# Second attention of a two-layer network: who issues the transfers of the rows of maxima

## The chip, the cores and the metric

One core of one Trainium2 chip runs the whole program. The time is that of the device for one execution, in microseconds (us), as the median of several runs. Before the change it is 4022.78 us, the median of 3 runs (4019.52 to 4030.75).

## What is computed

Two layers on x of shape (4, 2048, 256). Each normalizes x and adds two branches to it: the first layer a gated recurrence and an attention over 4 chosen heads of 64, the second a causal attention over 16 heads of 16 and a feed-forward branch. The change lies in the second layer's attention alone:

```
Q, K, V = xn @ W_q + b_q, xn @ W_k + b_k, xn @ W_v + b_v      (B, S, 256), split into 16 heads of 16
scores = einsum('bhid,bhjd->bhij', Qh, Kh) / sqrt(16)
scores = scores * causal - 1e10 * (1 - causal)
attn = softmax(scores, axis=-1)
vals = einsum('bhij,bhjd->bhid', attn, Vh)
return vals @ W_o + b_o
```

with B = 4 and S = 2048.

## The kernel before

The function `attend1` works through 16 units one after the other. A unit is one batch and four heads (G1 = 4), over all 2048 positions; the queries are cut into four blocks, 0 to 3, of 512. The tiles of a unit are `qs` and `ks` (queries and keys, each number split into parts, in 48 of every 64 rows) and `v`. There are two sets of them: units with an even number use `first_qs`, `first_ks`, `first_v`, those with an odd number `attend_qs`, `attend_ks`, `attend_v`.

**Two streams on TensorE.** The softmax needs each query's maximum before its exponentials are made. So the kernel forms the scores twice:

- Products for the maxima (L1627, into `item_ps`, 72 "pairs" in a unit, two in a group). VectorE reduces them (L1760) to `part`. When a block's are done it forms the negative maxima `peak` (L1784), TensorE transposes them (L1638) beside a later pair, and VectorE copies them out as `row` (L1764, the CAST). Four small DMA transfers (one for each head, 2 KB, from four rows of `row` into one row of `qs`, number 48 of a half of 64) then put them under the queries, where a row of ones in `ks` makes TensorE subtract the maximum within the score product.
- The 36 "groups" of the unit (L1661, scores transposed, 128 keys by up to 512 queries, four heads each), then the exponentials on ScalarE (L1710, into `probs`), then the products with the values (L1677, `pv`), one group later.

Groups 0 to 2 belong to block 0, 3 to 9 to block 1, 10 to 20 to block 2, 21 to 35 to block 3. In the last three groups of a block (0 to 2, 7 to 9, 18 to 20, 33 to 35) tiles on the diagonal must be masked: GpSimd does it on `probs` with an affine select (L1742), 4, 8 and 4 masks in the three groups, 64 in a unit. The product of such a group with the values waits for all of its masks (`masked`).

The pairs run 44 ahead of the groups (`LEAD`), that is 22 groups. So the rows of maxima are ready at these groups, and needed at the first group of their block, where TensorE waits for `row_in`:

| row of block | ready at group | needed at group |
|---|---|---|
| 2 of this unit | 0 | 10 |
| 3 of this unit | 15 | 21 |
| 0 of the next unit | 18 | 0 of the next |
| 1 of the next unit | 25 | 3 of the next |

**SyncE** issues all DMA transfers of this stage from one queue, in the order in which they are written. At the start of a unit, when the last group of the unit before is through (`pv_done`), it issues the load of the next unit (`load_unit`, L1460 and L1461): six transfers of 256 KB for `qs`, six for `ks`, and one of 1 MB for `v`. Then, group by group, it waits for `item_read` and issues either the four transfers of a row ("peak", L1600) or the store of a finished block ("turn", L1605, 128 KB); once in a unit also a load for the last stage (L1803 to L1805).

Both streams, and the things that ride with a pair, are given to each engine by the same generator:

```python
for _, t, n, rides in pairs_at(at, g):
    for kind, q, s in rides:
        e.wait_ge(item_read, number(t, n) + 1)
```

`item_read` is counted up by VectorE for every pair that it has read. `hold(e, passed)` adds one to a semaphore that nobody waits for; it stands between a wait and what follows. The first and the last units are written out, those between run in a loop of two units (`pipelined`).

Of the kernel before, what the change touches and what calls it, by code (L numbers as in the profile page):

```python
# [11 lines left out]
F32 = mybir.dt.float32  # L12
# [7 lines left out]
BLOCK = 512  # L20
S = BLOCK // P
# [5 lines left out]
G1 = 4  # L27
# [21 lines left out]
def pipelined(e, n, unroll, body, ahead=1, behind=1):  # L49

    last = n // unroll - 1

    def edge(current):
        def at(d):
            t = current + d
            return Step(t // unroll, t % unroll, unroll) if 0 <= t < n else None
        body(at)

    for t in range(-ahead, unroll + behind):
        edge(t)
    with e.Fori(1, last) as i:
        for k in range(behind, unroll + behind):
            body(lambda d: Step(i, k + d, unroll))
    for t in range(last * unroll + behind, n + behind):
        edge(t)
# [13 lines left out]
def wait(e, sem, value):  # L81

    if isinstance(value, int) and value <= 0:
        return
    e.wait_ge(sem, value)


def hold(e, passed):


    e.sem_inc(passed, 1)
# [23 lines left out]
def at_step(view, index):  # L115

    return view[bass.ds(index, 1)].squeeze(0) if not isinstance(index, int) else view[index]
# [1333 lines left out]
def load_unit(e, t, qs, ks, v, parts1, v1, arrived, v_arrived):  # L1451


    half = P // 2
    parts_v = parts1.rearrange("a r b (g u w d) n -> (b g) a r w d u n", g=H1 // G1, u=G1 // 2, w=2)
    for r, (tile, order) in enumerate(((qs, Q_PARTS), (ks, K_PARTS))):
        for n, a in enumerate(order):
            for w in range(2):
                first = w * half + n * DH1
                e.dma_start(tile[first:first + DH1].bitcast(F32), at_step(parts_v, t)[a, r, w]).then_inc(arrived, 16)  # L1460
    e.dma_start(v[:], at_step(v1, t)).then_inc(v_arrived, 16)  # L1461


def attend1(nc, parts1, v1, o1, ident, pick, later, early, load_last, passed):
# [8 lines left out]
    W, U = 2, G1 // 2  # L1473
    HALF = P // W
    R = 3 * DH1
# [17 lines left out]
    def diagonals(g):  # L1493
        q, pieces = GROUPS[g]
        return [p.pos for p in pieces if p.kt >= S * q]
# [31 lines left out]
    def number(t, n):  # L1527

        if isinstance(t, int) and t + n // NP == units:
            return units * NP + AFTER_LAST.index(n % NP)  # L1530
        return t * NP + n
# [5 lines left out]
    def pairs_at(at, g):  # L1537

        for x in (2 * g + LEAD, 2 * g + 1 + LEAD):
            d, n = x // NP, x % NP  # L1540
            s, before = at(d), at(d - 1)
            if s is None and before is None:
                continue
            t = s.t if s is not None else before.t + 1
            rides = [(kind, q, at(d - back)) for kind, q, back in RIDES[n] if at(d - back) is not None]
            if s is not None or rides:
                yield s, t, n, rides
# [10 lines left out]
    with ExitStack() as ctx:  # L1558
        sb, pb, sem = names(nc, ctx, "attend1")
        qs, ks, v = ((early[n], sb(name, shape, dt)) for n, (name, shape, dt) in enumerate((  # L1560
            ("qs", [P, U, T], F32R), ("ks", [P, U, T], F32R), ("v", [P, KT, G1 * HV], F32))))
# [3 lines left out]
        peak, row = sb("peak", [P, P]), sb("row", [G1 * S, 2, P], F32R)  # L1565
# [6 lines left out]
        item_ready, item_read = sem("item_ready"), sem("item_read")  # L1572
        peaked, row_in = sem("peaked"), sem("row_in", 2)
# [5 lines left out]
        @block.sync  # L1579
        def _(e):  # L1580
            def load(s):

                wait(e, pv_done, (s.t - 1) * NG)
                if isinstance(s.t, int) and s.t == 1:
                    e.wait_ge(ones_ready, W)
                load_unit(e, s.t, qs[s.slot], ks[s.slot], v[s.slot], parts1, v1, unit_in[s.slot], v_in[s.slot])

            def body(at):
                if at(1) is not None and not (isinstance(at(1).t, int) and at(1).t == 0):
                    load(at(1))  # L1590
                for g in range(NG):
                    if g == LOAD_LAST_AT and at(0) is not None:
                        load_last(e, at(0).t)
                    for _, t, n, rides in pairs_at(at, g):
                        for kind, q, s in rides:
                            e.wait_ge(item_read, number(t, n) + 1)
                            if kind == "peak":
                                for h in range(G1):
                                    m = h % W * HALF + R
                                    e.dma_start(qs[s.slot][m:m + 1, h // W, q * BLOCK:(q + 1) * BLOCK].bitcast(F32)  # L1600
                                                .rearrange("o (s p) -> o s p", s=S),
                                                row[h * S:(h + 1) * S, q % 2].bitcast(F32)).then_inc(row_in[q % 2], 16)
                            if kind == "turn":
                                hold(e, passed)
                                e.dma_start(at_step(at_step(o1_v, s.t // (H1 // G1)), s.t % (H1 // G1))[q],  # L1605
                                            out[:, q % 2].rearrange("p s h d -> p s (h d)")).then_inc(out_stored[q % 2], 16)

            pipelined(e, units, 2, body)
            for n in range(2):
                e.wait_ge(out_stored[n], 16 * units * QB // 2)  # L1610
# [113 lines left out]
        @block.gpsimd  # L1724
        def _(e):
            for w in range(W):
                e.memset(ks[1][w * HALF + HALF // 2:(w + 1) * HALF].bitcast(F32), 1.0).then_inc(ones_ready, 1)
            e.wait_ge(ones_ready, W)

            def body(at):  # L1730
                s = at(0)
                if s is None:
                    return
                for g in range(NG):
                    for h in range(G1 if diagonals(g) else 0):
                        x = g * G1 + h
                        e.wait_ge(exp_done, s.t * N + x + 1)
                        hold(e, passed)

                        for pos in diagonals(g):  # L1740
                            tile = probs[:, x % RING, pos:pos + P]
                            e.affine_select(out=tile, in_=tile, compare_op=ALU.is_ge, fill=0.0, base=0,  # L1742
                                            pattern=[[1, P]], channel_multiplier=-1).then_inc(masked, 1)

            pipelined(e, units, 2, body)
# [50 lines left out]
def load_last(e, t, last, base, W_o):  # L1796

    wo, tile, last_in = last
    base_v = base.rearrange("(t s p) d -> t p s d", p=P, s=S)
    if isinstance(t, int):  # L1800
        if t == 0:
            e.dma_start(wo[:], W_o.rearrange("(c p) h -> p c h", p=P)).then_inc(last_in, 16)
        e.dma_start(tile[:, t], base_v[t]).then_inc(last_in, 16)  # L1803
    else:
        e.dma_start(tile[:, bass.ds(t, 1)].squeeze(1), at_step(base_v, t)).then_inc(last_in, 16)  # L1805
# [155 lines left out]
```

## Time and profile before

| | us |
|---|---|
| median of 3 runs | 4022.78 |
| lowest, highest | 4019.52, 4030.75 |
| the profiled execution's own time | 4034.61 |
| its span, first to last instruction | 4032.9 |
| TensorE busy in the span | 3656.3 (91%) |
| VectorE busy | 2921.4 (72%) |
| ScalarE busy | 2273.8 (56%) |
| GpSimd busy | 1566.6 (39%) |

In the profile PE is TensorE (PEld its weight loads), DVE VectorE, ACT ScalarE, POOL GpSimd, SP SyncE; a q behind a name is the engine's sequencer, so SPq rows are DMA issues, with the time that the issue took. A busy share is an average over stages with different limits. The second attention fills the time from about 2206 us (the first groups) to about 3960 us. "Idle before, <- releaser" at an instruction is the time its engine had waited and what ended it. PEclk is the TensorE clock that was granted, as a share of full speed: 1.00 is 2.4 GHz and 0.50 is 1.2 GHz.

### The profile page before, as it was taken

What the parts mean: (1) busy time and instruction counts of PE and PEld (TensorE: products, weight loads), DVE (VectorE), ACT (ScalarE), POOL (GpSimd) and SP (SyncE); (2) the same over time, 40 slices, a digit from 0 to 9 for tenths busy, and PEclk for the clock granted to TensorE, in tenths of its full rate; (3) what the DMA queues carried; (4) which work ended last, traced back from release to release, by engine and by line L of the source; (5) the groups of instructions that cost most, each with busy time, mean ns of one, the idle gap of its engine ahead of it and who ended that gap; (6) DMA issues with size and microseconds to landing.
All of it is one profiled execution on the core that took longest, in us unless ns stands there. A gap on an engine that the chain in (4) does not pass through costs nothing. (4 is left out here: it accounts for less than half of the span.)

```text
span 4032.9 us, 76777 instructions
## 1 busy us (share of the span) xinstructions
PE 3656.3 (91%) x24368; PEld 2022.6 (50%) x24368; DVE 2921.4 (72%) x3996; ACT 2273.8 (56%) x4059; POOL 1566.6 (39%) x1926
## 2 busy tenths in 40 slices
PE   6767799999999999989996989889898989989898
PEld 3456355555555555467773433444334444444436
DVE  6734888888878888357766877777777787878732
ACT  7822355555555555434440766666766676767762
POOL 1100488887878888754441111111111111211110
PEclk9978799999999999989995999998999898989978
DMA  3335001101101101046675033333333333322205
GB/s 127 119 130 200 32 9 38 40 9 38 40 7 41 38 9 60 11 151 209 209 191 127 19 48 54 54 54 53 54 48 54 53 54 44 50 41 45 47 12 168
DMA packets 249989, 280.88 MB, mean 70 GB/s; under 512 B 65146, under 2 KB 208634, under 8 KB 239354
## 3 DMA queue, kind: packets, MB, share of 16 engines
q1 hardware_dynamic: 247354, 275.41, 28.0%
q8 instruction: 216, 3.54, 0.4%
q14 instruction: 179, 1.47, 0.1%
q10 hardware_dynamic: 2240, 0.46, 0.1%
HBM read 149.33 MB, written 117.44 MB: 66 GB/s over the span
## 5 line engine op out<-in xcount | busy, mean ns | idle before, releaser
L1760 DVE TENSOR_REDUCE attend_part<-attend_item_ps 128x2 f32<-128x1024 f32 (+3 forms) x1280 | 1294.8, 1060 | 344.5 <-PE attend_item_ps L1627 234.8
L1710 ACT ACTIVATE attend_probs<-attend_score_ps 128x512 f32<-128x512 f32 (+1 forms) x2304 | 1178.0, 574 | 596.8 <-PE attend_score_ps L1661 581.3
L927 POOL TENSOR_TENSOR attend_sum_p<-attend_sum_p,attend_probs 128x512 f32<-128x512 f32 x640 | 881.2, 1406 | 176.4 <-ACT attend_probs L901 172.2
L901 ACT ACTIVATE attend_probs<-attend_score_ps,attend_scale_u 128x512 f32<-128x512 f32 x1024 | 625.8, 687 | 533.5 <-PE attend_score_ps L810 524.6
L1742 POOL TENSOR_SCALAR_AFFINE_SELECT attend_probs<-attend_probs 128x128 f32<-128x128 f32 x1024 | 277.4, 295 | 1506.2 <-ACT attend_probs L1710 1502.6
L960 DVE TENSOR_REDUCE attend_part<-attend_item_ps 128x1 f32<-128x512 f32 x1024 | 657.1, 685 | 103.4 <-PE attend_item_ps L820 99.7
L1661 PE MATMUL attend_score_ps<-first_qs,first_ks 49*128 49x512 f32 (+3 forms) x1280 | 336.2, 453 | 64.3 <-DMA first_qs<-attend_row 48.5
L1661 PE MATMUL attend_score_ps<-attend_qs,attend_ks 49*128 49x512 f32 (+3 forms) x1280 | 357.4, 472 | 36.1 <-DMA attend_qs<-attend_row 27.0
L1677 PE MATMUL attend_pv_ps<-attend_probs,attend_v 128*32 128x512 f32 (+3 forms) x2560 | 328.0, 594 | 13.0 <-POOL attend_probs L1742 8.4
L1661 PEld LDWEIGHTS attend_score_ps<-attend_qs,attend_ks 49*128 49x128 f32 x1280 | 178.2, 205 | 320.4 <-ACT attend_probs L1710 254.7
L1661 PEld LDWEIGHTS attend_score_ps<-first_qs,first_ks 49*128 49x128 f32 x1280 | 167.8, 195 | 323.4 <-ACT attend_probs L1710 240.8
L1677 PE MATMUL attend_pv_ps<-attend_probs,first_v 128*32 128x512 f32 (+3 forms) x2560 | 312.5, 571 | 13.5 <-POOL attend_probs L1742 7.5
L1627 PE MATMUL attend_item_ps<-first_ks,first_qs 48*128 48x512 f32 (+3 forms) x1280 | 276.0, 451 | 33.4 <-DVE attend_part L1760 23.1
L820 PE MATMUL attend_item_ps<-attend_k_hi,attend_q_hi 64*128 64x512 f32 x1024 | 266.0, 482 | 42.7 <-DVE attend_part L960 28.4
L1627 PE MATMUL attend_item_ps<-attend_ks,attend_qs 48*128 48x512 f32 (+3 forms) x1280 | 264.0, 433 | 15.3 <-DVE attend_part L1760 12.5
L810 PE MATMUL attend_score_ps<-attend_q_hi,attend_k_hi 64*128 64x512 f32 x1024 | 240.4, 446 | 7.2 <-ACT attend_probs L901 3.7
L833 PE MATMUL attend_pv_ps<-attend_probs,unit_v 128*64 128x512 f32 x1024 | 234.2, 599 | 0.0
L833 PE MATMUL attend_pv_ps<-attend_probs,attend_v 128*64 128x512 f32 x1024 | 233.8, 598 | 0.0
L810 PE MATMUL attend_score_ps<-attend_minus,attend_unit_row 64*128 64x512 f32 x1024 | 215.1, 399 | 0.0
L820 PEld LDWEIGHTS attend_item_ps<-attend_k_hi,attend_q_hi 64*128 64x128 f32 x1024 | 120.9, 195 | 153.6 <-DVE attend_part L960 126.3
L1627 PEld LDWEIGHTS attend_item_ps<-first_ks,first_qs 48*128 48x128 f32 x1280 | 147.2, 206 | 100.3 <-DVE attend_part L1760 73.9
L1627 PEld LDWEIGHTS attend_item_ps<-attend_ks,attend_qs 48*128 48x128 f32 x1280 | 145.2, 201 | 67.8 <-DVE attend_part L1760 51.2
(227 smaller groups left out, 5217.6 us busy)
## 6 DMA issues: line engine op xcount, KB each, us to landing
qk<-project_qk SPq DMA_DIRECT2D x32, 512.0 KB, 3.7
parts<-middle_hi SPq DMA_DIRECT2D x32, 512.0 KB, 3.7
parts<-middle_lo SPq DMA_DIRECT2D x32, 512.0 KB, 4.4
v<-between_vs SPq DMA_DIRECT2D x64, 256.0 KB, 3.1
attend_v<-v SPq DMA_DIRECT2D x12, 1024.0 KB, 24.9
first_qs<-parts SPq DMA_DIRECT2D x48, 256.0 KB, 9.1
first_ks<-parts SPq DMA_DIRECT2D x48, 256.0 KB, 20.1
attend_qs<-parts SPq DMA_DIRECT2D x48, 256.0 KB, 8.7
```

The costliest lines, as they stand in the source:

```text
L810: mm = e.matmul(score_ps[:, y % BANKS], lhs, rhs, start=(n == 0), stop=(n == 3))
L820: e.matmul(item_ps[:, slot], q_hi[s.side][rows, s.q * BLOCK + j * P:s.q * BLOCK + (j + 1) * P], k_hi[s.side][rows, kc * BLOCK:(kc + 1) * B ...
L833: mm = e.matmul(pv_ps[w * DH0:(w + 1) * DH0, :], v[s.side][:, x, w * DH0:(w + 1) * DH0], probs[:, x % RING, w], start=(x == 0), stop=(x == ...
L901: e.activation(probs[:, x % RING, w], score_ps[:, (x * W + w) % BANKS], ACT.Exp, scale=scale_u[:, s.side, w:w + 1]).then_inc(exp_done, 1)
L927: e.tensor_tensor(sum_p[:, s.slot, w], a, probs[:, x % RING, w], ALU.add).then_inc(added_p, 1)
L960: e.tensor_reduce(part[:, w, x // QB, x % QB:x % QB + 1], item_ps[:, slot], AX.X, ALU.max).then_inc(item_read, 1)
L1627: mm = e.matmul(bank[:, w, pos:pos + width], qs[s.slot][rows, u_, tile:tile + P], ks[s.slot][rows, u_, kc * BLOCK:kc * BLOCK + width], sta ...
L1661: mm = e.matmul(score_ps[:, x % BANKS, pos:pos + width], ks[s.slot][rows, h // W, kt * P:(kt + 1) * P], qs[s.slot][rows, h // W, q * BLOCK ...
L1677: mm = e.matmul(pv_ps[h * HV:(h + 1) * HV, off:off + width], v[s.slot][:, kt, h * HV:(h + 1) * HV], probs[:, (g * G1 + h) % RING, pos:pos ...
L1710: e.activation(probs[:, x % RING, columns_of(g)], score_ps[:, x % BANKS, columns_of(g)], ACT.Exp, scale=DH1 ** -0.5).then_inc(exp_done, 1)
L1742: e.affine_select(out=tile, in_=tile, compare_op=ALU.is_ge, fill=0.0, base=0, pattern=[[1, P]], channel_multiplier=-1).then_inc(masked, 1)
L1760: last = e.tensor_reduce(part[:, u_ * W:(u_ + 1) * W, j, kc], bank[:, :, pos:pos + width], AX.X, ALU.max)
```

## The change

The four transfers of each row of maxima, with the wait on `item_read` ahead of them, leave SyncE's program and stand in GpSimd's. GpSimd's transfers have a queue of their own. In GpSimd's program the issue of group g stands ahead of the masks of group g. SyncE keeps the loads and the stores. What is transferred, and who waits for it, stays.

```diff
@@ block.sync, body @@
                     for _, t, n, rides in pairs_at(at, g):
                         for kind, q, s in rides:
-                            e.wait_ge(item_read, number(t, n) + 1)
-                            if kind == "peak":
-                                for h in range(G1):
-                                    m = h % W * HALF + R
-                                    e.dma_start(qs[s.slot][m:m + 1, h // W, q * BLOCK:(q + 1) * BLOCK].bitcast(F32)
-                                                .rearrange("o (s p) -> o s p", s=S),
-                                                row[h * S:(h + 1) * S, q % 2].bitcast(F32)).then_inc(row_in[q % 2], 16)
                             if kind == "turn":
+                                e.wait_ge(item_read, number(t, n) + 1)
                                 hold(e, passed)
@@ block.gpsimd, body @@
-                s = at(0)
-                if s is None:
-                    return
                 for g in range(NG):
-                    for h in range(G1 if diagonals(g) else 0):
+                    for _, t, n, rides in pairs_at(at, g):
+                        for kind, q, s in rides:
+                            if kind == "peak":
+                                e.wait_ge(item_read, number(t, n) + 1)
+                                hold(e, passed)
+                                for h in range(G1):
+                                    m = h % W * HALF + R
+                                    e.dma_start(qs[s.slot][m:m + 1, h // W, q * BLOCK:(q + 1) * BLOCK].bitcast(F32)
+                                                .rearrange("o (s p) -> o s p", s=S),
+                                                row[h * S:(h + 1) * S, q % 2].bitcast(F32)).then_inc(row_in[q % 2], 16)
+                    s = at(0)
+                    for h in range(G1 if s is not None and diagonals(g) else 0):
```

SyncE before, inside the loop, from the last piece of a unit's load on:

```order
L1461 DMA attend_v<-v 128x2048
L1596 ISA
L1600 DMA first_qs<-attend_row 1x4x128 [waits attend1_item_read]
L1600 DMA first_qs<-attend_row 1x4x128 x3
L1596 ISA
L1605 ISA [waits attend1_item_read]
```

and SyncE now, at the same kind of place (here the load of `first_v`):

```order
L1461 DMA first_v<-v 128x2048
L1597 ISA
L1599 ISA [waits attend1_item_read]
L1599 ISA
L1599 DMA o<-attend_out 128x4x64
```

The row's four transfers stood behind the 13 of the load; now the store of a block follows the load directly.

GpSimd before, at the top of the loop, which is group 0 of a unit (L1742 are the masks):

```order
L63 UNCONDITIONAL_BRANCH
L63 ISA
L1742 AFFINE_SELECT attend_probs<-attend_probs 128x128 [waits attend1_exp_done]
L1737 ISA
L1742 AFFINE_SELECT attend_probs<-attend_probs 128x128 [waits attend1_exp_done]
```

and now (L1744 are the masks):

```order
L63 UNCONDITIONAL_BRANCH
L63 ISA
L1733 DMA attend_qs<-attend_row 1x4x128 [waits attend1_item_read]
L1733 DMA attend_qs<-attend_row 1x4x128 x3
L1739 ISA
L1744 AFFINE_SELECT attend_probs<-attend_probs 128x128 [waits attend1_exp_done]
```

The four transfers of block 2's row, and the wait for VectorE's copy of it, stand in front of group 0's masks.

GpSimd before, in a unit that is written out, from block 1's last masks to block 2's first:

```order
L1742 AFFINE_SELECT attend_probs<-attend_probs 128x128
L1742 AFFINE_SELECT attend_probs<-attend_probs 128x128 [waits attend1_exp_done] x9
L1742 AFFINE_SELECT attend_probs<-attend_probs 128x128
```

and now:

```order
L1744 AFFINE_SELECT attend_probs<-attend_probs 128x128 [waits attend1_exp_done] x4
L1733 DMA first_qs<-attend_row 1x4x128 [waits attend1_item_read]
L1733 DMA first_qs<-attend_row 1x4x128 x3
L1733 DMA attend_qs<-attend_row 1x4x128 [waits attend1_item_read]
L1733 DMA attend_qs<-attend_row 1x4x128 x3
L1744 AFFINE_SELECT attend_probs<-attend_probs 128x128 [waits attend1_exp_done] x5
```

Between them stand the row of block 3 (group 15) and, directly in front of group 18's masks, the next unit's row of block 0.

## Rows read from the trace of the kernel before

**Rows 1.** Waits, 2206 to 3960 us: total us, times, longest

```profile
POOL attend_probs L1742 <- ACT attend_probs L1710: 1502.6, 472, 48.1
...
PE attend_pv_ps L1677 <- POOL attend_probs L1742: 15.9, 47, 1.0
```

**Rows 2.** Line L1600: issue in ns (min/median/max), who waited for it (us, times)

```profile
L1600 SPq DMA_DIRECT2D first_qs<-attend_row x128: 572/573/654, 2168.9 to 3776.8; - x128
...
  PE attend_score_ps L1661: 75.5, 14
  PEld attend_score_ps L1661: 13.7, 2
```

**Rows 3.** Timeline of PE: start, us, instruction, [idle before <- releaser]

```profile
2638.54 1.06 PE L1677 MATMUL attend_pv_ps<-attend_probs,first_v 128*32 128x512 f32 x8 [0.38 <-ACT attend_u L1720]
...
2668.81 0.78 PE L1661 MATMUL attend_score_ps<-first_qs,first_ks 49*128 49x512 f32 x1 [7.22 <-DMA first_qs<-attend_row]
...
2699.18 1.06 PE L1677 MATMUL attend_pv_ps<-attend_probs,first_v 128*32 128x512 f32 x8
...
2752.86 1.93 PE L1677 MATMUL attend_pv_ps<-attend_probs,attend_v 128*32 128x512 f32 x8
...
2781.71 0.79 PE L1661 MATMUL attend_score_ps<-attend_qs,attend_ks 49*128 49x512 f32 x1 [3.15 <-DMA attend_qs<-attend_row]
```

**Rows 4.** Timeline of SP, from the start of unit 4

```profile
2636.77 3.03 SPq L1460 DMA_DIRECT2D attend_qs<-parts  x6
...
2643.15 0.36 SPq L1461 DMA_DIRECT2D attend_v<-v  x1
2643.66 2.46 SPq L1600 DMA_DIRECT2D first_qs<-attend_row  x4
```

**Rows 5.** Timeline of DVE: the copies of three rows of maxima

```profile
2637.10 0.27 DVE L1764 CAST attend_row<-attend_item_ps 16x128 fp32r<-16x128 f32 x1
...
2697.45 0.27 DVE L1764 CAST attend_row<-attend_item_ps 16x128 fp32r<-16x128 f32 x1
...
2749.26 0.27 DVE L1764 CAST attend_row<-attend_item_ps 16x128 fp32r<-16x128 f32 x1
```

**Rows 6.** DMA issues, 2636 to 2669: KB each, median us to landing

```profile
attend_v<-v SPq DMA_DIRECT2D x1, 1024.0 KB, 24.8
```

**Rows 7.** Windows: length, busy PE, PEld, DVE, ACT, POOL; PEclk, DMA share, GB/s

```profile
2650.00:2656.00 6.00, 6.00 (x43) 2.20 (x37) 5.50 (x5) 4.58 (x9) 0.77 (x3) 1.00 1.02 120
...
2668.80:2681.60 12.80, 12.79 (x65) 5.52 (x65) 7.07 (x6) 6.74 (x13) 0.00 (x0) 0.50 0.01 2
...
2746.10:2753.00 6.90, 6.23 (x37) 4.10 (x41) 2.90 (x4) 3.58 (x8) 1.64 (x6) 0.53 0.37 64
...
64.00:76.00 12.00, 8.88 (x33) 4.66 (x32) 9.96 (x25) 11.01 (x17) 3.31 (x2) 1.00 0.40 131
...
274.00:280.00 6.00, 5.83 (x19) 4.64 (x20) 3.28 (x6) 0.84 (x2) 0.00 (x0) 0.72 0.75 294
```

**Rows 8.** Windows: block 1's first mask to block 2's; unit 5, sum of units 1 to 14

```profile
2771.83:2807.95 36.12, 32.16 (x272) 14.61 (x268) 26.27 (x33) 23.18 (x46) 4.32 (x17) 0.86 0.26 52
...
sum 541.61, PE 453.42 PEld 203.51 DVE 367.67 ACT 324.33 POOL 60.58; mean PE 32.39 PEld 14.54 DVE 26.26 ACT 23.17 POOL 4.33
```

**Rows 9.** Timeline of POOL: four masks in a row; first mask of block 2 and 3

```profile
2631.51 1.03 POOL L1742 TENSOR_SCALAR_AFFINE_SELECT attend_probs<-attend_probs 128x128 f32<-128x128 f32 x4 [0.42 <-ACT attend_probs L1710]
...
2696.72 0.29 POOL L1742 TENSOR_SCALAR_AFFINE_SELECT attend_probs<-attend_probs 128x128 f32<-128x128 f32 x1 [34.25 <-ACT attend_probs L1710]
...
2736.17 0.29 POOL L1742 TENSOR_SCALAR_AFFINE_SELECT attend_probs<-attend_probs 128x128 f32<-128x128 f32 x1 [31.84 <-ACT attend_probs L1710]
```

**Rows 10.** The page: the costliest group of GpSimd's, busy us and mean ns

```profile
L927 POOL TENSOR_TENSOR attend_sum_p<-attend_sum_p,attend_probs 128x512 f32<-128x512 f32 x640 | 881.2, 1406 | 176.4 <-ACT attend_probs L901 172.2
```

**Rows 11.** Timeline of PE, first layer: two gaps

```profile
65.86 1.06 PE L374 MATMUL recurrence_y_ps<-program_ident,recurrence_y 128*128 128x128 f32 x8 [1.78 <-ACT recurrence_yt L346]
...
274.17 0.47 PE L502 MATMUL project_qk_ps<-project_x_hi,project_w_hi 128*128 128x512 f32 x1 [2.12 <-ACT project_x_hi L591]
```

## The prediction

> **What bounds the kernel now.** The page's busy shares are averages over stages with different limits, and the change touches the second attention alone, 16 units from about 2206 to 3960 us. So I read that stretch's list of waits [rows 1] and then, for the line that the change moves, who waits for it [rows 2]: TensorE's score products waited 75.5 us for the rows of maxima in 14 places, and its weight loads 13.7 us in 2, some 89 us in all.
>
> Where it lies is shown by TensorE's timeline [rows 3]: in the unit that begins near 2636 us, the first score product of block 2 starts at 2668.81 after 7.22 us of idleness. SyncE's timeline says why [rows 4]. At the unit's start SyncE first issues the next unit's load, 13 transfers from 2636.77 to 2643.51, and only then the four small transfers of block 2's row, 2643.66 to 2646.12, although VectorE had the row ready at 2637.37 (CAST, 2637.10 + 0.27) [rows 5]. The load's last piece lands 24.8 us after its issue, about 2668.0 [rows 6], 0.8 us before the product starts. The rows, issued behind the load in one queue, come when the load is through. So the wait is a queue's order, not bandwidth: a row is 2 KB.
>
> The stall costs more than its length. The granted TensorE clock is 1.00 (2.4 GHz) before it and 0.50 (1.2 GHz) for the 12.8 us from 2668.80 to 2681.60 [rows 7].
>
> **What the change removes.** I measure stall and slow clock together, as the time from the first triangular mask of block 1 to that of block 2, which is 11 groups of products. The 14 units from 1 to 14 need 541.61 us for it [rows 8]. An undisturbed pace is 39.45 us for the 15 groups from block 2's to block 3's masks (2696.72 to 2736.17) [rows 9], 2.63 us a group, 28.93 for 11. If GpSimd's transfers do not queue behind the load, 541.61 - 14 x 28.93 = **136.6 us** goes. The row would have 24 us (2637.4 to 2661.6) to land; what then ends last in a group is TensorE's own chain again. On SyncE 64 x 4 issues of 0.573 us go [rows 2]; SyncE has nothing else due then, so that alone is worth nothing. The next unit's load keeps its place (only the first one moves up, to the stage's start, where nobody waits for it), and its queries and keys are first used four groups after block 2's first product: nothing there.
>
> **What it adds.** GpSimd gets the same 256 transfers and 64 waits on `item_read`. GpSimd does little in this stage: masks of 0.29 us each [rows 9], for which it waits 1502.6 us in all [rows 1]. For the rows of block 3 (group 15) and of block 1 (group 25) no mask is near, and the issue hides in that idleness. The other two rows stand at the worst places: block 2's at group 0 and the next unit's block 0's at group 18, in front of that group's four masks, and TensorE's next product with the values waits for all four. Masks whose exponentials are ready now wait for VectorE's CAST and then for four issues. With d for one issue:
> - Group 0, 10 units: CAST ends 2637.37, four issues 4d, four masks back to back 1.03 us (a row of x4 [rows 9]): masks done at 2638.44 + 4d, 0.04 us for the wait allowed. The product starts at 2638.54 [rows 3]. Stall 4d - 0.1.
> - Group 0, the 6 units just behind a turn of the loop, where TensorE is late already (its clock is at 0.53 from 2746.10 to 2753.00 [rows 7]): CAST ends 2749.53, masks done 2750.6 + 4d, product at 2752.86. Stall 4d - 2.3.
> - Group 18, 15 units: CAST ends 2697.72, masks done 2698.8 + 4d. Product at 2699.18, four masks now done at 2699.12. Stall 4d - 0.3 (0.32 used).
>
> Together 31 x 4d - (1.0 + 13.8 + 4.8) = **124d - 19.6 us**. TensorE takes its work in order and has no later work to pull forward; ScalarE and VectorE run dry behind it. I count nothing as regained.
>
> **d is not in this trace**, since GpSimd issues no transfer. Below: its shortest instruction in this stage, 0.29 us [rows 9]; the same transfer issued by SyncE, 0.573, is nearer in kind, as it is the same work [rows 2]. Above: GpSimd's long instruction, 1.406 us [rows 10]. The transfer has no tensor to read, so I do not go beyond. Nothing decides between 0.573 and 1.406; I take the middle, **0.99**, and keep both for the range. So 124 x 0.99 - 19.6 = 103.2 us of stalls, each 3.6 to 3.9 us long (1.7 at the six).
>
> The row for SyncE's issue is 0.573 us. The Trainium skill ("DMA: Bandwidth & Descriptors", Latency and other measured facts) gives a first byte at about 600 ns for SyncE's way and about 1 us for GpSimd's, whose descriptors its cores write in software; taking 1.0 us for d as an estimate from that page would give 124 - 19.6 = 104 us of stalls, where the row's 0.573 gives 51.
>
> **The clock's part.** Unit 5's row stall was 3.15 us [rows 3], and its 11 groups took 36.12 [rows 8]: 36.12 - 28.93 - 3.15 = 4.0 us more, at a mean clock of 0.86 over the stretch. So the 10 + 15 longer stalls cost another 25 x 4.0 = 100 us; at the six others the clock is down already, and I add none.
>
> **Sum:** 103.2 + 100 - 136.6 = **+66.6 us**. The profiled execution took 4034.6 us (its span 4032.9); it becomes 4101.2. That execution is 11.8 us above the median of the three runs, 4022.8; against the median the forecast is **4089.4 us**.
>
> **The rivals.**
> 1. *Faster: the issues are short and their stalls leave the clock alone.* At d = 0.573 the stalls are 51.5 us, 2.2 us at most. If the clock stays up, 51.5 - 136.6 = -85.1: 3937.7 us. For it: behind a gap of 1.78 us in the first stage the clock is 1.00 over 12 us. Against it: behind a gap of 2.12 us its mean is 0.72 over 6 us [rows 7, 11]. With the fall every time this d gives 51.5 + 100 - 136.6 = +15. The point from which it decides: with the falls the change loses from d = 0.45 up, without them only from d = 1.26. Chance 0.21.
> 2. *The issue does not hold GpSimd's masks at all.* Then only -136.6 is left: 3886.2 us. For it: SyncE's small issue ends long before its transfer lands. Against it: the masks stand behind the issues on an engine that takes its instructions in order. Chance 0.07.
> 3. *The two prices cancel*, as with d near 0.6 and some of the stalls followed by a fall: 4022.8, within 0.3%. Chance 0.08.
> 4. *The rows still land with the load*, because both queues share the same 16 engines, whose busy share is 1.02 while the load runs [rows 7]. Then nothing is gained, and the stalls come on top: +203.2, 4226.0 us. For it: that share. Against it: the row is now issued about 2638 to 2642, ahead of half the load, instead of behind all of it. Chance 0.06.
>
> The Trainium skill speaks against the change here ("DMA: Bandwidth & Descriptors", Issuing engines are not separate DMA queues): transfers from several engines run on the same 16 engines and interleave, so a second issuer saves only the sequencer's time. By that rule this is rival 4's result; the same page (Queues, rings and completion order) has each engine take turns between queues packet by packet, which is the forecast's side. No row here shows two loaded queues at once.
>
> That the change does not do what it says is excluded by the order of instructions: SyncE's row transfers are gone and GpSimd has them.
>
> **How the numbers follow.** The forecast has 0.58. 0.3% (12 us) is about what a measurement of this kernel can tell from no change. Slower by more: 0.58 + 0.06 = 0.64. Same: 0.08. Faster: 0.21 + 0.07 = 0.28. The forecast's own range is d from about 0.65 to 1.406: at 1.406, 124 x 1.406 - 19.6 + 100 - 136.6 = +118, and with a fall of their own at the six units (24) +142, 4165 us; at 0.65, +24, 4047. Its end above is the range's, rounded to 4170. Below, rival 1 is taken in and rival 2 is not: 3935. Left out are rival 2, rival 4 and a little on both sides, 0.2.
>
> **What the profile after would show.** GpSimd issue rows for `attend_row`, 256 of them, with d; no TensorE wait on a DMA for `attend_row`, and the 11 groups from block 1 to block 2 at 28.9 us in all units with the clock at 1.00. In exchange TensorE's wait for the masks (now 15.9 us [rows 1], and some more on its weight loads) rises to about 100 us, in 31 pieces at groups 0 and 18, with the clock at 0.50 behind 25 of them. The forecast is wrong if d is below about 0.5, if 2 us stalls leave the clock up, if the masks start beside the issues, or if the rows land no earlier than now.

## The result, and the profile after

The change is slower. Before: 4021.15 us median (4012.01 to 4030.75, 4 runs); after: 4071.97 us (4063.99 to 4087.59, 4 runs). The ratio is 1.0131, 95% interval 1.0092 to 1.0169. Run again beside other kernels (E7) it was 1.0110 (1.0076 to 1.0144). The two profiled executions took 4034.61 and 4063.99 us, the one high and the other low in its range, so the profiles differ by 29 us where the medians differ by 51. E7's profiled execution took 4077.95, 43 us above the first.

First the lines of the page and of the list of waits that answer to [rows 1, 2]. In the page's last line q0 is GpSimd's queue (packets, MB, share of the 16 engines); a wait is given in us in total, times and longest:

```profile
PE 3704.0 (91%) x24368; PEld 2049.3 (50%) x24368; DVE 2920.7 (72%) x3996; ACT 2273.6 (56%) x4059; POOL 1691.5 (42%) x2182
...
q0 software_dynamic: 8192, 0.55, 0.2%
```

```profile
PEld attend_pv_ps L1671 <- POOL attend_probs L1744: 97.2, 118, 5.4
...
PE attend_pv_ps L1671 <- POOL attend_probs L1744: 83.2, 70, 5.2
```

TensorE's waits for `attend_row` are gone from the list. In their place its wait for GpSimd's masks went from 15.9 to 83.2 us. GpSimd's 256 issues stand in two rows of 128. This is the first (ns min/median/max), and below it the landing of all transfers out of `attend_row`:

```profile
L1733 POOL DMA_DIRECT2D first_qs<-attend_row x128: 518/521/704, 2168.3 to 3794.0; - x128
...
DMA to landing us min/median/max: 1.5/1.7/17.5
```

One issue takes 0.521 us. How the two places look is seen in unit 4 (timelines of GpSimd, VectorE and TensorE, first group 0, then group 18):

```profile
2646.88 2.06 POOL L1733 DMA_DIRECT2D first_qs<-attend_row  x4 [2.10 <-DVE attend_row L1766]
2648.93 2.49 POOL L1744 TENSOR_SCALAR_AFFINE_SELECT attend_probs<-attend_probs 128x128 f32<-128x128 f32 x10
...
2701.63 2.12 POOL L1733 DMA_DIRECT2D attend_qs<-attend_row  x4 [6.13 <-DVE attend_row L1766]
```

```profile
2646.02 0.27 DVE L1766 CAST attend_row<-attend_item_ps 16x128 fp32r<-16x128 f32 x1
...
2700.78 0.27 DVE L1766 CAST attend_row<-attend_item_ps 16x128 fp32r<-16x128 f32 x1
```

```profile
2650.01 1.94 PE L1671 MATMUL attend_pv_ps<-attend_probs,first_v 128*32 128x512 f32 x8 [2.92 <-POOL attend_probs L1744]
...
2704.83 1.94 PE L1671 MATMUL attend_pv_ps<-attend_probs,first_v 128*32 128x512 f32 x8 [2.27 <-POOL attend_probs L1744]
```

The CAST ends at 2646.29 and the first issue starts at 2646.88: 0.59 us of hand-over. Four issues take 2.06 us, and the masks stand behind them, ten in a row without a pause: their exponentials were ready. TensorE's product with the values waits 2.92 us at group 0, of which it had waited 0.38 before the change [rows 3], and 2.27 at group 18. Stalls of 2.6 to 2.9 us stand at group 0 in ten units, stalls of 2.2 to 2.3 at group 18 in fourteen, and one of 5.21 in unit 7, whose length was not looked into. TensorE then runs at half clock. That is in the windows behind the two stalls of unit 4 (busy PE, PEld, DVE, ACT, POOL; PEclk, DMA share, GB/s):

```profile
2650.00:2663.00 13.00, 12.87 (x77) 5.95 (x77) 7.07 (x9) 6.04 (x13) 3.07 (x12) 0.50 1.04 122
2704.80:2718.00 13.20, 13.04 (x73) 5.63 (x73) 7.07 (x6) 6.15 (x13) 3.09 (x12) 0.51 0.17 50
```

**The balance of the stage.** I cut each of the 16 units at the end of the first exponential of a group, on ScalarE, and summed the windows. TensorE's work in them is the same before and after. So a change of its busy time is the clock's, and the rest of the change of length is idleness. Sums over 16 units, for groups 0 to 9, 9 to 14 and 17 to 25, before:

```profile
sum 406.24, PE 387.10 PEld 177.32 DVE 328.45 ACT 302.27 POOL 114.86; mean PE 24.19 PEld 11.08 DVE 20.53 ACT 18.89 POOL 7.18
...
sum 342.74, PE 259.44 PEld 119.94 DVE 192.38 ACT 169.62 POOL 23.39; mean PE 16.22 PEld 7.50 DVE 12.02 ACT 10.60 POOL 1.46
...
sum 346.30, PE 327.19 PEld 147.88 DVE 286.77 ACT 267.11 POOL 69.95; mean PE 20.45 PEld 9.24 DVE 17.92 ACT 16.69 POOL 4.37
```

and after:

```profile
sum 480.72, PE 439.79 PEld 203.87 DVE 329.47 ACT 302.83 POOL 144.96; mean PE 27.49 PEld 12.74 DVE 20.59 ACT 18.93 POOL 9.06
...
sum 215.92, PE 201.15 PEld 95.45 DVE 191.16 ACT 167.56 POOL 23.41; mean PE 12.57 PEld 5.97 DVE 11.95 ACT 10.47 POOL 1.46
...
sum 427.91, PE 379.83 PEld 172.00 DVE 287.56 ACT 268.45 POOL 97.17; mean PE 23.74 PEld 10.75 DVE 17.97 ACT 16.78 POOL 6.07
```

| groups | length | TensorE busy (clock) | rest (idle) | units with PEclk under 1.00, before and after |
|---|---|---|---|---|
| 0 to 9 | +74.5 | +52.7 | +21.8 | 6, 16 |
| 9 to 14, where block 2's row was waited for | -126.8 | -58.3 | -68.5 | 13, 0 |
| 17 to 25 | +81.6 | +52.6 | +29.0 | 1, 14 |
| together | +29.3 | +47.0 | -17.7 | |

This is the whole of the 29 us between the two profiles. TensorE waits 17.7 us *less* than before and the kernel is still slower: one stall of up to 7 us in a unit, with one fall of the clock behind it, became in most units two shorter ones with a fall behind each. The six units of groups 0 to 9 that were under 1.00 before are the first and the five behind a turn of the loop.

In E7's profile of the same kernel groups 0 to 9 and 17 to 25 sum to:

```profile
sum 475.16, PE 435.19 PEld 201.94 DVE 329.52 ACT 301.93 POOL 144.17; mean PE 27.20 PEld 12.62 DVE 20.60 ACT 18.87 POOL 9.01
...
sum 446.50, PE 401.01 PEld 180.96 DVE 287.94 ACT 268.63 POOL 96.81; mean PE 25.06 PEld 11.31 DVE 18.00 ACT 16.79 POOL 6.05
```

The stalls are the same there (2.9 and 2.2 us), but TensorE's busy time in groups 17 to 25 is 21 us more than in the first profile, with 15 units under 1.00 instead of 14. So executions of one kernel differ in how much slow clock they get behind the same stalls.

### The profile page after: what moved, and what is told of

Same layout as the page of the kernel before. It is cut to its first block and busy times, and to the rows that moved or that the text cites. A ratio compares the mean times of both kernels' runs of the same rounds, so it can differ in the third digit from the quotient of the medians.

```text
span 4062.3 us, 76841 instructions
## 1 busy us (share of the span) xinstructions
PE 3704.0 (91%) x24368; PEld 2049.3 (50%) x24368; DVE 2920.7 (72%) x3996; ACT 2273.6 (56%) x4059; POOL 1691.5 (42%) x2182
## 5 line engine op out<-in xcount | busy, mean ns | idle before, releaser
L960 DVE TENSOR_REDUCE attend_part<-attend_item_ps 128x1 f32<-128x512 f32 x1024 | 657.1, 686 | 103.2 <-PE attend_item_ps L820 99.3
L1744 POOL TENSOR_SCALAR_AFFINE_SELECT attend_probs<-attend_probs 128x128 f32<-128x128 f32 x1024 | 271.0, 293 | 778.3 <-ACT attend_probs L1704 775.6
L1671 PE MATMUL attend_pv_ps<-attend_probs,attend_v 128*32 128x512 f32 (+3 forms) x2560 | 345.9, 628 | 40.1 <-POOL attend_probs L1744 37.3
L1671 PE MATMUL attend_pv_ps<-attend_probs,first_v 128*32 128x512 f32 (+3 forms) x2560 | 328.8, 599 | 48.8 <-POOL attend_probs L1744 45.9
L1733 POOL DMA_DIRECT2D first_qs<-attend_row x128 | 66.0, 522 | 327.1 <-DVE attend_row L1766 318.0
```

Source lines behind the costliest of these rows:

```text
L960: e.tensor_reduce(part[:, w, x // QB, x % QB:x % QB + 1], item_ps[:, slot], AX.X, ALU.max).then_inc(item_read, 1)
L1671: mm = e.matmul(pv_ps[h * HV:(h + 1) * HV, off:off + width], v[s.slot][:, kt, h * HV:(h + 1) * HV], probs[:, (g * G1 + h) % RING, pos:pos ...
```

## The experiments

Each is a small edit of one of the two kernels. Ratios are to the kernel before, with 95% intervals.

**E1. The rows behind the masks.** In the changed kernel GpSimd issues the rows of groups 0 and 18 after the masks of groups 2 and 20, in `block.gpsimd`:

```diff
-                    for _, t, n, rides in pairs_at(at, g):
-                        ...
+                    if not diagonals(g):
+                        rows(at, g)
...
+                    if g in LAST:
+                        for late in range(g - 2, g + 1):
+                            rows(at, late)
```

> GpSimd still issues all rows from its own queue, but the two that stood in front of masks (groups 0 and 18) are issued behind the last masks of their block (groups 2 and 20). Theory (the queue of its own gains some 127 us, and the whole loss is masks that wait for the CAST and four issues, with the clock falls behind them): TensorE's wait for masks falls back to about 16 us, no stall of over 2 us but at the turns of the loop, groups 9 to 14 at 13.5 us in every unit: about 127 us faster than before, some 3894 us. Rival (issuing from GpSimd costs something besides, such as slower masks, or transfers that disturb others): the gain is clearly less, 3930 us or more.

Measured: 3954.92 us, ratio 0.9824 (0.9806 to 0.9842). The masks' part is right: TensorE's wait for masks is 16.5 us. But it lies 60 us above the 3894 that I expected, inside the rival's 3930 or more, though neither of the reasons that the rival named is what the trace shows. The wait for the row came back, smaller, and mostly in the even units. TensorE's timeline and the transfers of unit 6 (KB each, us to landing):

```profile
2835.26 0.79 PE L1655 MATMUL attend_score_ps<-first_qs,first_ks 49*128 49x512 f32 x1 [2.89 <-DMA first_qs<-attend_row]
```

```profile
attend_v<-v SPq DMA_DIRECT2D x1, 1024.0 KB, 24.8
o<-attend_out SPq DMA_DIRECT2D x1, 128.0 KB, 23.0
first_qs<-attend_row POOLq DMA_DIRECT2D x4, 2.0 KB, 17.0
```

Here the row is issued 7.3 us after the load's start, when all 13 pieces have been issued, from a queue of its own, and it needs 17.0 us to land. In unit 4 of the change it was issued 1.2 us after the load's start:

```profile
o<-attend_out SPq DMA_DIRECT2D x1, 128.0 KB, 17.1
first_qs<-attend_row POOLq DMA_DIRECT2D x4, 2.0 KB, 10.6
```

and 1.6 us are the median of all such rows of `first_qs`, most of which go with no load about. So a queue of its own lets a row overtake only a part of what is in flight. The windows of groups 9 to 14 sum to 254.9 us here, against 342.7 before and 215.9 in the change and in E2. These 39 us are most of the 49 between the profiles of E1 and E2; the other 10 were not traced.

**E2. SyncE's row ahead of the load.** One edit of the kernel before, in `block.sync`; nothing is issued by GpSimd:

```diff
-                if at(1) is not None and not (isinstance(at(1).t, int) and at(1).t == 0):
-                    load(at(1))
                 for g in range(NG):
+                    if g == 1 and at(1) is not None and not (isinstance(at(1).t, int) and at(1).t == 0):
+                        load(at(1))
```

> The kernel before with one edit: SyncE issues the next unit's load after group 0's row instead of ahead of it; GpSimd issues nothing. Theory (the stall before was only the order in one queue): the same 127 us go, about 3894 us, equal to the rows behind the masks within 0.3%. Rival (a queue of its own is what lets the row through, for instance because even rows issued ahead are held by the load's traffic): block 2's wait stays at several us a unit, and the time is 3950 us or more.

Measured: 3903.89 us, ratio 0.9697 (0.9680 to 0.9715). In five rounds more (E9) it was 3900.94 us, 0.9693 (0.9680 to 0.9706).

> SyncE's row ahead of the load once more, in five rounds, for a firm number of the version that beats both: 3.0% below before (2.8 to 3.2%), about 3903 us.

That is 1.3% below E1, where equal times were expected. TensorE's list has no wait for a row, its wait for masks is 17.1 us, and the windows of groups 9 to 14 sum to 215.9 us, as in the change, with the clock at 1.00 in all 16. SyncE's timeline shows the new order at the start of a unit, the row and then the load:

```profile
2695.89 2.64 SPq L1600 DMA_DIRECT2D attend_qs<-attend_row  x4
2698.86 0.93 SPq L1460 DMA_DIRECT2D first_qs<-parts  x2
```

**E8. The row in the middle of the load, on SyncE.** The six pieces of `qs`, then block 2's row, then `ks` and `v`:

```diff
-                    load(at(1))
+                    load(at(1), (0,))
                 for g in range(NG):
+                    if g == 1 and at(1) is not None and not (isinstance(at(1).t, int) and at(1).t == 0):
+                        load(at(1), (1, 2))
```

> All on SyncE, no transfer by GpSimd: of the next unit's load the six pieces of qs are issued first, then block 2's row, then the six of ks and v. The row then stands behind six of 13 pieces (1.5 of 4 MB), about where GpSimd issued it in the change. Theory (what counts is only how much of the load is ahead of the row): it lands some 9 to 12 us after its issue, in time; no wait at group 10, about 3900 us as with the row first. Rival (only a second queue lets a row pass a load in flight): the wait of 3 to 7 us a unit returns and the time is 3960 to 4025 us.

Measured: 3900.46 us, ratio 0.9700 (0.9681 to 0.9719), as with the row first. TensorE waits for a row in no unit; the trace does not say when these rows landed, so the 9 to 12 us of the expectation stay unconfirmed. SyncE's timeline of a unit:

```profile
2600.37 3.03 SPq L1460 DMA_DIRECT2D attend_qs<-parts  x6
2603.55 2.47 SPq L1603 DMA_DIRECT2D first_qs<-attend_row  x4
2606.34 2.95 SPq L1460 DMA_DIRECT2D attend_ks<-parts  x6
```

What had to change was only how much of the load stands ahead of the row. One queue does it.

**E3. Two issues in front of the masks, two behind.** In the changed kernel:

```diff
-                                for h in range(G1):
+                                for h in range(G1 // 2 if diagonals(g) else G1):
...
+                    for late in range(g - 2, g + 1) if g in LAST else ():
+                        ...
+                                    for h in range(G1 // 2, G1):
```

> The changed kernel, but of the four issues in front of masks only two stay; the other two go behind the block's last masks. Each mask delay shrinks by 2 x 0.52 = 1.04 us: TensorE's stalls from 2.9 to 1.9 us at group 0 and from 2.2 to 1.2 us at group 18. Theory A (the clock falls come with the longer stalls and go with these): the falls at group 18 vanish and perhaps those at group 0; stalls 16 x 1.9 + 15 x 1.2 = 48 us against a gain of 127: about 3943 us. Theory B (any stall at these places brings the fall): 48 + some 90 - 127 = +11, about 4032 us.

Measured: 3977.59 us, ratio 0.9877 (0.9843 to 0.9911), between the theories, and each holds at one place. The stalls are 1.9 us at group 0, in nine units, and 1.15 to 1.19 at group 18, as worked out. Behind the short ones the clock stays up: in the windows of groups 17 to 25 it is under 1.00 in 2 of 16 units, one of them unit 7, behind a stall of 4.18 us, the other the last unit, where it was so before the change too. In the change it was 14. A stall of group 18 and what follows it:

```profile
2674.79 1.06 PE L1671 MATMUL attend_pv_ps<-attend_probs,first_v 128*32 128x512 f32 x8 [1.19 <-POOL attend_probs L1744]
```

```profile
2674.80:2686.00 11.20, 10.39 (x105) 5.01 (x109) 8.66 (x10) 7.37 (x16) 3.99 (x14) 1.00 0.22 60
```

Those 17 to 25 windows sum to 377.0 us instead of 427.9. At group 0 the clock is under 1.00 in 12 units instead of 16. Six of the 12 are those that were under it before the change; of the nine units with a stall of 1.9 us five fell and four did not.

**E4. Every issue twice.** The changed kernel, and behind each row's four transfers four more of the same data into a spare tile that nobody reads, with a semaphore that VectorE also waits for before it writes the row again:

```diff
+                                for h in range(G1):
+                                    e.dma_start(spare[:, h, q % 2].rearrange("o (s p) -> o s p", s=S),
+                                                row[h * S:(h + 1) * S, q % 2].bitcast(F32)).then_inc(spare_in[q % 2], 16)
```

> The changed kernel with every issue doubled: four more transfers of the same row into a spare tile, eight issues in front of the masks. The delay grows by 4 x 0.52 = 2.08 us in 31 places. If the falls of the clock are there already and do not lengthen, it costs 31 x 2.08 = 64 us over the change, about 4136 us. If the clock's part grows with the stall (falls also at the few places that had none, longer ones elsewhere), 80 to 110 us over the change, 4150 to 4180 us. If the issue were not what delays the masks, no change: 4072 us.

Measured: 4101.16 us, ratio 1.0188 (1.0156 to 1.0221), that is 0.6% above the change's 1.0131, some 23 us (by E7's 1.0110 it would be 31). The stalls grew as expected:

```profile
2658.05 1.94 PE L1672 MATMUL attend_pv_ps<-attend_probs,first_v 128*32 128x512 f32 x8 [4.94 <-POOL attend_probs L1748]
```

4.94 us instead of 2.92, and 4.2 instead of 2.2. So the issue does delay the masks. But the added 64 us of stalls cost less than half of that, which neither theory had expected. The sums of the windows, groups 0 to 9 and 17 to 25:

```profile
sum 495.63, PE 413.89 PEld 191.88 DVE 328.55 ACT 302.67 POOL 177.19; mean PE 25.87 PEld 11.99 DVE 20.53 ACT 18.92 POOL 11.07
...
sum 451.38, PE 372.32 PEld 170.45 DVE 286.96 ACT 268.75 POOL 133.07; mean PE 23.27 PEld 10.65 DVE 17.94 ACT 16.80 POOL 8.32
```

Idleness (length less PE busy) is 81.7 + 79.1 us against 40.9 + 48.1 in the change, 71.8 more. Busy time is 33.4 less. At the stall of unit 4 windows of 1 to 2 us show how. In the change the clock is 1.00 until some 2.5 us into the stall and then 0.50 for about 13.6 us, nearly all of it work. Here it is 0.50 from about 2 us into the stall for about 10.2 us, and 3 of these pass in the stall itself, in which no work runs slowly. (The moments are estimates, from the means of the windows in which the clock changed.) That other units go the same way is not shown.

**E5 and E6. The two halves.** E5 issues only block 2's row by GpSimd, E6 all but block 2's; the rest stays with SyncE. Both have one semaphore for each block instead of one for two.

```diff
                         for kind, q, s in rides:
+                            if kind == "peak" and q == 2:
+                                continue
...
-                            if kind == "peak":
+                            if kind == "peak" and q == 2:
```

(E5; in E6 the two conditions are `q != 2`.)

> Only block 2's row is issued by GpSimd (ahead of group 0's masks); the other three rows go back to SyncE. The semaphores of the rows are one for each block instead of one for two. Theory (the parts add): the gain of groups 9 to 14, 126.8 us, and the cost of group 0 alone (43.1 us in groups 0 to 2, 31.3 in 2 to 9): 52 us faster than before, about 3973 us. Rival (the costs are not where the stalls stand, for instance the two places share one loss): within 12 us of before, or of a gain of 127.

> The other half: blocks 0, 1 and 3 by GpSimd, block 2's row by SyncE behind the load, as before (one semaphore for each block). Theory: no gain, the old wait of some 6 us a unit stays, and the cost of group 18 (81.7 us in groups 17 to 25 in the change) is added: about 4105 us, the slowest but for none. Rival (the waits overlap with what is already lost): 4060 us or less.

> The change as it stands, on this chip beside the two halves: 4072 us (1.3% above before). The halves' differences to before should add up to it: -52 + 82 = +30 by the stage sums, within their intervals.

Measured: E5 3986.91 us, 0.9903 (0.9879 to 0.9927); E6 4113.97 us, 1.0192 (1.0144 to 1.0239); the change beside them (E7) 4076.90 us, 1.0110 (1.0076 to 1.0144). Against the 4024.82 us of before these are -38, +89 and +52: the halves add up to +51, with intervals of about 10 us on the one and 19 on the other. E5 lies 14 us above what was expected, E6 9. E6's windows of groups 9 to 14 sum to 339.1 us: its old wait stayed.

The traces place both costs. GpSimd's masks mark the places; sums over 15 units, us:

| | block 1's first mask to block 3's (groups 10 and 18 in it) | block 3's first mask to the next block 1's (group 0 in it) |
|---|---|---|
| before | 1164.3 | 448.0 |
| E2, row first on SyncE | 1037.4 | 440.6 |
| E5, block 2's row by GpSimd | 1036.8 | 519.6 |
| E6, the other three | 1248.9 | 446.2 |
| the change (E7) | 1119.0 (1136.7) | 521.5 (519.5) |

E5 has the whole gain and the whole cost of group 0, E6 neither, but 85 us more in the part with group 18. Block 2's row alone is a gain, even with its cost at group 0; the next unit's block 0 row at group 18 is a pure loss, since SyncE's wait for it had cost nobody anything.

## Why the prediction came out as it did

The direction, the mechanism and the range were right, and the size was near: +66.6 us forecast, +51 measured by the medians. The near size, and even the sign, owe something to luck: the price of an issue was taken nearly twice too high, and what else was off partly made up for it.

- **d, taken as 0.99 us: measured 0.521.** This is the term that was mis-sized most, and what went wrong is the choice of the middle between two ends of which one was nearer in kind. The lower end, SyncE's 0.573 for the same transfer [rows 2], was the right one, and even a little high. With 0.521 the forecast's own sum is 124 x 0.521 - 19.6 + 100 - 136.6 = +8.4 us, inside the 12 us that it called no change. The Trainium skill's 1 us for GpSimd's way ("DMA: Bandwidth & Descriptors", Latency and other measured facts) is the latency to a first byte; as a price for an issue it was an estimate of mine, and the trace does not bear it out.
- **The hand-over, taken as 0.04 us: measured 0.59** (0.58 at group 18). In 31 places these 0.55 us are 17 us, which brings the sum to +25. Together the two terms make the product with the values start 2.5 us later at group 0 and 2.3 at group 18, instead of 3.9 and 3.6; the product of unit 4 starts 3.72 us after the CAST's end where it started 1.17 after it before.
- **Stalls, 103.2 us: measured 50.8** as more idleness in the two stretches (21.8 + 29.0). The waits for masks themselves grew by 67.3 us (83.2 - 15.9). Of the 16 us between the two about 4 are the 0.38 us that ten of these products had waited for ScalarE before. TensorE's weight loads waited for ScalarE 463.5 us instead of 495.4, which may be the rest; that is not shown.
- **The gain, 136.6 us: measured 126.8.** The wait for the row went in every unit, with its slow clock (E2 and E8 show that it was the order in SyncE's queue). The undisturbed pace was taken too fast: 2.63 us a group from block 2's later groups, where groups 9 to 14 need 2.70 (215.92 / 16 / 5). In E2, where nothing disturbs them, the forecast's own 11 groups take 414.74 us over units 1 to 14 instead of 541.61, which is 126.9 less.
- **The clock, 100 us: measured 105.3** (52.7 + 52.6). There are 23 new units under 1.00 (10 and 13) for the 25 forecast. They cost 93.4 us of busy time, 4.1 each, where the forecast had 4.0. The other 11.9 lie in the six units that were under 1.00 already, for which the forecast added none.
- **Sum:** 50.8 + 105.3 - 126.8 = +29.3 us between the profiles, where the forecast's terms gave +66.6. The medians differ by more than these two profiles do; E7's profile shows that the slow clock makes such differences.

The rivals: the first needed a short d *and* a clock that stays up. It had the d. But stalls of 2.2 us brought the fall almost as surely as those of 2.9 (12 of 14 units), and then the same terms gave +15, not -85. E3 shows where its condition begins to hold: 1.9 us brought a fall in five of nine units, 1.2 us in none. The second did not come (E4), and the third not either, though by the terms as measured it was nearer than its chance of 0.08 says. The fourth, that rows land no earlier because all queues share the same engines, was wrong for the change, where the row lands 10.6 us after its issue and had some 24 to do it in, and yet it had a true part: E1's row, issued 6 us later, took 17.0 and was waited for.

The Trainium skill's rule that several issuers save only the sequencer's time ("DMA: Bandwidth & Descriptors", Issuing engines are not separate DMA queues) was nearer to the truth than I gave it: E2 and E8 get all of the gain on SyncE's own queue, and what GpSimd's queue added was an earlier place. The prediction had read rival 4 out of that rule; but the same section says that the transfers interleave, and that is what let the row through. That engines take turns between queues (the Trainium skill, "DMA: Bandwidth & Descriptors", Queues, rings and completion order) agrees with E1's row overtaking the store issued beside it (17.0 against 23.0 us).

## What to carry to other kernels

When a small transfer comes late, look first at what stands ahead of it in its own queue: moving it in front of the bulk load gave 3.0% here, while moving it to another engine's queue won as much at that place, put other waits and slow clock in two others, and cost 1.3% in all. A transfer's issue is an instruction on its engine; do not put it in front of work that others wait for, nor so late that it misses its own deadline (E1). And count stalls of the clocked engine one by one, not only by their sum: here less idleness in more pieces was slower, since nearly every piece of over 2 us brought its own stretch at half clock.

## What was not expected of the hardware

- GpSimd issues a 2 KB transfer of four rows in 0.521 us, less than SyncE's 0.573; but 0.58 to 0.59 us pass between the end of VectorE's copy and the first issue.
- A 2 KB transfer from a queue of its own landed in 1.6 us as the median, in 10.6 us when it was issued 1.2 us into a load of 13 transfers, and in 17.0 us when it was issued 7.3 us into it.
- Stalls of 1.2 us left the clock up in all 14 units that had one, 1.9 us brought a fall in five of nine, 2.2 to 2.3 us in 12 of 14, and 2.6 to 2.9 us in all ten.
- Doubling the issues lengthened the stalls by about 2 us each and the kernel by less than half of the sum, because TensorE's busy time, at the same work, fell by 33 us. Why the slow stretch did not grow with the stall was not tried.
- Whether 0.59 us is due to the added semaphore step (`hold`) between the wait and the issue was not tried.
